# A two-layer AdaLN network on eight cores: the split of the first feed-forward's inner units moved from 10 and 6 to 16 and 0

**Trace summary.** How to read it: one execution, slowest core, us unless ns; L and a number is a source line. 1 busy time by engine, 2 the same in 40 slices (tenths; PEclk the granted TensorE clock), 3 DMA queues, 4 the chain that set the end, 5 groups by cost and what they waited for, 6 DMA issues and landing times.

```text
span 690.2 us, 9275 instructions; the slowest of 8 cores (684.3 to 690.2 us)
## 1 busy us (share of the span) xinstructions
PE 524.4 (76%) x3666; PEld 343.7 (50%) x3666; DVE 481.1 (70%) x820; ACT 274.1 (40%) x341; POOL 270.5 (39%) x186
## 2 busy tenths in 40 slices
PE   3999068999989899997979456646745565698998
PEld 3846045555545576664433143434534343575476
DVE  4157249588888525568686999999999999965001
ACT  1222001334343468645676443333343334154410
POOL 1000031399998001001112787677777667001100
PEclk9999569699999999999995756765588777599999
DMA  8914684000000000000000101001100100000001
GB/s 224 304 50 152 177 250 135 3 2 3 1 4 2 3 2 2 3 0 1 2 1 32 60 31 62 31 30 47 46 31 31 61 30 1 0 1 0 1 15 47
DMA packets 19682, 32.45 MB, mean 47 GB/s; under 512 B 4051, under 2 KB 12755, under 8 KB 19635
## 3 DMA queue, kind: packets, MB, share of 16 engines
q1 hardware_dynamic: 18406, 30.73, 14.5%
q10 hardware_dynamic: 1232, 1.12, 0.5%
HBM read 24.25 MB, written 1.21 MB: 37 GB/s over the span
## 4 chain that ended last, share of the span: by engine, by line
PE 42%; DVE 29%; issue 14%; DMA 5%; ACT 5%; SPq 3%; POOL 0%; DVEq 0%; POOLq 0%; ACTq 0%
DVE arena L1312 10%; DVE arena L1324 9%; PE PS L1553 5%; PE PS L1510 5%; DVE slots L1149 4%; PE PS L1797 4%; PE PS L1807 4%; PE PS L1523 3%; DMA arena<-arena 3%; SPq L511 2%; PE PS L1383 2%; PE PS L1782 2%; DMA arena<-in_WqT 2%; PE PS L1424 2%; PE PS L1657 2%
## 5 line engine op out<-in xcount | busy, mean ns | idle before, releaser
L1757 PE MATMUL PS<-ident,arena 128*128 128x128 f32 x512 | 101.8, 364 | 95.3 <-DVE arena L1324 68.7
L719 POOL TENSOR_TENSOR arena<-arena 128x1024 f32<-128x1024 f32 x64 | 151.6, 2371 | 56.3 <-DVE arena L1324 52.8
L1757 PEld LDWEIGHTS PS<-ident,arena 128*128 128x128 f32 x512 | 82.4, 189 | 127.6 <-DVE arena L1324 59.7
L1324 DVE TENSOR_TENSOR_SCAN arena<-PS,arena 128x1024 f32<-128x1024 f32 x64 | 145.1, 2272 | 0.0
L1149 DVE TENSOR_REDUCE slots<-PS 128x1 f32<-128x512 f32 (+1 forms) x192 | 98.6, 553 | 43.0 <-PE PS L1513 30.3
L918 ACT ACTIVATE PS<-arena,a_neg 128x1024 f32<-128x1024 f32 x64 | 71.5, 1117 | 87.6 <-DVE arena L1324 87.0
L893 ACT ACTIVATE arena<-PS 128x1024 f32<-128x1024 f32 x72 | 73.6, 1024 | 76.6 <-PE PS L1523 56.0
L1312 DVE SCALAR_TENSOR_TENSOR arena<-PS,c_t,arena 128x512 f32<-128x512 f32 x112 | 77.8, 728 | 2.1 <-PE PS L1757 1.7
L1510 PE MATMUL PS<-arena 96*128 96x512 bf16 (+1 forms) x192 | 62.7, 350 | 6.2 <-DVE slots L1149 2.7
L1523 PE MATMUL PS<-arena 99*128 99x128 bf16 x576 | 58.0, 224 | 2.2 <-DMA arena<-n_pieces 1.9
L1553 PE MATMUL PS<-arena 128*32 128x128 f32 x1152 | 53.7, 284 | 0.0
(11 more groups left out here) (237 smaller groups left out, 857.4 us busy)
## 6 DMA issues: line engine op xcount, KB each, us to landing
arena<-b_d SPq DMA_DIRECT2D x16, 512.0 KB, 3.6
arena<-arena SPq DMA_DIRECT2D x24, 256.0 KB
z_first<-in_x SPq DMA_DIRECT2D x2, 512.0 KB, 8.0
arena<-in_WqT SPq DMA_DIRECT2D x1, 1024.0 KB, 12.2
arena<-in_WkT SPq DMA_DIRECT2D x1, 1024.0 KB, 15.1
w_in<-in_WvT SPq DMA_DIRECT2D x1, 1024.0 KB, 17.7
X<-in_L_ffn_W_expT SPq DMA_DIRECT2D x1, 1024.0 KB, 13.7
w_con<-in_L_ffn_W_con SPq DMA_DIRECT2D x1, 1024.0 KB, 9.9
```

The lines of the kernel that those rows point to most:

```text
L719: u_ready.step(pool.tensor_tensor(u_r[n % URING], dtx[:, d], bb[(s + 1) % 2], ALU.mult))
L1324: h_ready.step(V.tensor_tensor_scan(h_r[n % HRING], a_psum[n % 2], u_r[n % URING], 0.0, ALU.mult, ALU.add))
L1757: last = tr(PS[:, TURN_BANKS[n % len(TURN_BANKS)], d * P:(d + 1) * P], h_r[(s * DTL + d) % HRING][:, i * P:(i + 1) * P], ident[:, :])
```

**Old kernel.**

| | before |
|---|---|
| median of 3 runs | 691.6 us (690.85 to 693.91) |
| the profiled execution | 691.98 us, span 690.2 us, slowest core |
| spans of the eight cores | 684.3 to 690.2 us |
| TensorE busy | 524.4 us (76%) |
| VectorE busy | 481.1 us (70%) |
| ScalarE busy | 274.1 us (40%) |
| GpSimd busy | 270.5 us (39%) |

**Task.**

```python
x = L0_attn_x                                   # (8, 1024, 256), one sequence per core
h = layernorm(x) * (1 + ca) + sa                # layer 0: causal attention, 16 heads
x = x + ga * attention(h)
h = layernorm(x) * (1 + cb) + sb
# the first feed-forward: M = 64 channels, each with its own INNER = 16 units
s = h @ Win + bin_                              # (tokens, 64)
r = relu(s[..., None] * W1 + b1)                # (tokens, 64, 16)
g = einsum('btmh,mh->btm', r, W2) + b2          # sum over the 16 units of a channel
x = x + gb * (g @ Wout + bout)
...
x = x + ga1 * selective_scan(layernorm(x) ...)  # layer 1: convolution, 512 channels x 16 states
x = x + gb1 * butterfly_ffn(layernorm(x) ...)   # 1024 hidden, gelu
```

**Change tried.** All sixteen inner units take the way over ScalarE and TensorE. The constant `J_PE` becomes 16, so sixteen diagonal matrices are made on VectorE ahead of it (128 x 128 each), and ScalarE's relus and TensorE's products are placed 0.7 apart in place of 1. VectorE's loop over six units goes with its three buffers, and the eviction of `g0` becomes an addition of `b2` alone.

```diff
--- before.py
+++ after.py
@@ -93,7 +93,7 @@
     V_STEP, V_BANKS, UP_STEPS = 0, (4, 5), (10, 12, 14, 16)
     MADE, SSM_LOADS = 8, 9
 
-    J_PE = J - 6
+    J_PE = J
 
 
     HRING, URING, ABANKS, OUT_BANKS = 7, 4, (4, 6), (4, 5)
@@ -298,9 +298,9 @@
 
 
         front = [[part(first + i * QU, QU) for i in range(7)] for first in (2 * T, at - NT * DI // 2)]
-        s0, g0, g0_v = ([f[n] for f in front] for n in range(3))
+        s0, g0 = ([f[n] for f in front] for n in range(2))
         r0 = [f[3:] for f in front]
-        r0_v = [[part(8 * T + i * QU, QU) for i in range(2)], [path_half[:, i * QU:(i + 1) * QU] for i in range(2)]]
+
 
 
         yg = [part((2 + i) * DI, DI) for i in range(2)]
@@ -828,7 +828,7 @@
                 s0_ready[h].step(A(s0[h], PS[:, FRONT[h][0], 0:QU], ACT.Identity, bias=bin2))
                 wait(s0_ready[h], 1)
                 for j in range(J_PE):
-                    yield place(h, 24 + j)
+                    yield place(h, 24 + 0.7 * j)
                     if j >= 4:
                         wait(r0_used[h], j - 3)
                     r0_ready[h].step(A(r0[h][j % 4], s0[h], ACT.Relu, bias=b1[:, j:j + 1], scale=w1[:, j:j + 1]))
@@ -1215,20 +1215,9 @@
                 yield place(h, 10)
                 norm_half(1, h)
 
-                for j in range(J_PE, J):
-                    yield place(h, 24 + 2 * (j - J_PE))
-                    wait(s0_ready[h], 1)
-                    r, g = r0_v[h][j % 2], g0_v[h]
-                    own_(V.tensor_scalar(r, s0[h], w1[:, j:j + 1], b1[:, j:j + 1], ALU.mult, ALU.add))
-                    if j == J_PE:
-                        own_(V.tensor_scalar(g, r, 0.0, w2[:, j:j + 1], ALU.max, ALU.mult))
-                    else:
-                        own_(V.tensor_scalar(r, r, 0.0, w2[:, j:j + 1], ALU.max, ALU.mult))
-                        own_(V.tensor_tensor(g, g, r, ALU.add))
                 yield place(h, 36)
                 wait(r0_used[h], J_PE)
-                g0_ready[h].step(V.scalar_tensor_tensor(out=g0[h], in0=PS[:, FRONT[h][1], 0:QU], scalar=b2, in1=g0_v[h],
-                                                        op0=ALU.add, op1=ALU.add))
+                g0_ready[h].step(V.tensor_scalar(g0[h], PS[:, FRONT[h][1], 0:QU], b2, None, ALU.add))
                 yield place(h, 39)
                 wait(x_biased[h], 1)
                 residuals(h, ffn0_psum[h], ffn0_added[h], X)
@@ -1607,7 +1596,7 @@
                                   start=(k == 0), stop=(k == CT - 1))
                 s0_psum[h].step(last)
                 for j in range(J_PE):
-                    yield place(h, 25 + j)
+                    yield place(h, 25 + 0.7 * j)
                     wait(r0_ready[h], j + 1)
                     r0_used[h].step(mm(PS[:, FRONT[h][1], 0:QU], diag_w2[:, j], r0[h][j % 4],
                                        start=(j == 0), stop=(j == J_PE - 1)))
```

**Predicted.** The prediction took TensorE to bound the kernel where the change acts. It summed 2.9 us for the first half and 2.2 us for the second to 5.1 us, and predicted 696.5 us, from 693.0 to 700.0.

**Outcome.** New time over old: 1.0089, so slower.

The changed kernel took 699.1 us (median of 7 runs, 697.2 to 731.0) beside 693.5 us for the kernel before (7 runs, 690.9 to 715.6); executions that one die disturbed are in these medians and not in the ratio. The ratio is 1.0089, with a 95% interval of 1.0062 to 1.0115: slower by about 6.2 us (0.0089 of 691.6), 4.3 to 8.0 by the interval. The profiled execution has a span of 697.3 us on its slowest core.

The account below looks back on a forecast made before the run.

Parts of the forecast that it names:

- The way and the place: Both halves' feed-forward, where TensorE bounds the kernel: the change makes it slower, chance 0.68.
- both terms of the sum: Delay on the path: 2.9 us in the first half's feed-forward and 2.2 us in the second half's.
- VectorE's work was free: Feed-forward of both halves: VectorE's products are off the path; about 7 us of each half leaves VectorE.
- The first half's term: First half's feed-forward beside attention: each unit lengthens a step by a relu or a product, 6 x 0.48 = 2.9 us.
- The second half's term: Second half's feed-forward: TensorE gets 6 x 0.47 = 2.8 us more, partly into its gaps, estimated at 2.2 us.
- The set-up of six more diagonal matrices: Made where the attention waits for other engines, at no cost.
- The other side: TensorE's waits swallow most added products, second half's delay falls into slack before the states: 692.5 us; faster 0.07, within 0.5% 0.25.

**Why the prediction was right, and where its sizes were off.**

The kernel became 0.9% slower (ratio 1.0089, 1.0062 to 1.0115). The forecast was 696.5 us, from a sum of 5.1 us (696.7 by the sum alone); over the 691.6 us of before that is a ratio of 1.0071, inside the interval. The way and the place were right; both terms of the sum were too small. The two stretches named below grew by 7.2 us together where 5.1 was forecast, and that the forecast still lies inside the interval is in part owed to the interval's width (4.3 to 8.0 us).

**Main cause.** Six units in each half moved from VectorE, which the path did not wait for, to TensorE, whose work sets when the feed-forward's output product can start in both places, and to ScalarE, for which TensorE waits in the first. The first half's stretch, from the s0 eviction to the attention's last exponential, went from 22.9 to 27.3 us, the second half's, from the s0 eviction to the residual addition, from 11.2 to 14.0 us, on all eight cores alike; with the second half put back to ten and six units its stretch was 11.3 us again. With the products of the six units left out the two stretches were 22.3 and 11.5 us, so the products carry most of it.

**VectorE's work was free: right.** It has 13 us less to do (467.6 beside 481.1 us busy), and none of it shows as time. In the first half it had sat idle before the g0 addition; in the second TensorE reached the output product only after VectorE's chain had ended. This holds for the six units. VectorE's normalization behind the first half's output product is on the path: the last exponential came 8.1 us after the start of the output product in every kernel.

The Trainium skill, "ScalarE: Activation LUTs", section "Rules for kernel authors", advises VectorE for relu because there it is up to about three times faster per element in bf16. No run here has this relu in bf16. In fp32 a relu with its scale and bias took 0.50 us on ScalarE (nine in 4.54 us); on VectorE one pass was shorter, but the unit takes two of them, 0.41 + 0.35 us, the second of which also applies w2. So the rate was not the reason here; these six units were better kept on VectorE because its time was idle.

**The first half's term: right in kind, too small.** It was put at 6 x 0.48 = 2.9 us, a relu or a product per unit. It measured 4.4 us, because a step of the attention pays for both, the product's work and a wait for its relu. The parts, from the stretch's lengths:

| first half's stretch, us | length | step to it |
|---|---|---|
| before | 22.9 | |
| sixteen units 0.7 places apart, without the products of six | 22.3 | -0.6 |
| their products, without their relus | 25.8 | +3.5 |
| the whole change | 27.3 | +1.5 |

The 3.5 us are six products, 2.8 us at 0.47 us each, and the 0.58 us for which the output product now waits for the g0 eviction. They show in three places: one step of the attention grows from 1.65 to 2.52 us with two products more, the next from 1.13 to 2.51 us with three, and the last product with that wait adds 1.28 us. The 1.5 us are two steps that grow again from 2.51 to 3.24 us, since the products wait for relus that stand behind an exponential on ScalarE. The -0.6 us fit the closer spacing of the first ten units: TensorE waits for a relu in three steps there (0.26, 0.40 and 0.40 us idle) and in four before (0.26 and three times 0.40), but the spacing alone was not tried. With the same work and the products placed one step behind their relus the stretch was 25.2 us and the ratio to before 1.0035 (1.0006 to 1.0064). The wait is thus a matter of order, the products are not. Part of that ratio may be TensorE's clock: between the two stretches that kernel took 25.3 us at a granted clock of 1.00 on most cores, the changed one 26.7 us, with a granted clock of 0.50 for 3 us on its slowest core.

**The second half's term: 2.2 us forecast, 2.8 us measured.** It was expected that a part of the products would fit into TensorE's gaps. None did: 6 x 0.47 = 2.8 us came in full. From the first of the half's products to the end of the output product TensorE was busy for all of 9.39 us before and for all of 12.21 us after. Its gap of 1.22 us lies ahead of the first product, where it waits for the first relu, so no product can go there. Leaving out the six relus left the stretch at 14.1 us, leaving out the six products brought it to 11.5.

**The set-up of six more diagonal matrices: free, as forecast.** The first half's stretch starts at 269.8 us in the median of the cores, before and after. VectorE made all sixteen in 3.21 us and then stood idle for 4.21 us.

**The other side: no slack.** The strongest case against was that TensorE's waits or slack ahead of the states would swallow the delay. In the first half TensorE's waits grew instead, and in the second it had none behind the first product. The stretch from the second half's end to the first state product is 48.0 us before and after in the median of the cores, so the delay arrived at the states.

**What to carry to other kernels.**

Work taken from an engine that the path doesn't wait for gains nothing, however much of it there is; ask first what the receiving engines do in that very stretch. Where two engines work in turn within a step, count the product and the wait apart: leaving out only the producers and then only the consumers shows each. Placing consumers one step behind their producers takes the wait away, not the work, and what hangs on the last consumer comes a step later. Where two kernels differ in a stretch that the change does not touch, look at the granted clock there first.

**What the hardware showed that was not expected.**

ScalarE's queue of exponentials did not bound a step whose products read earlier exponentials (the kernel keeps four): with the products of six units left out, one step of TensorE took 1.13 us while ScalarE had 2.6 us of relus and exponential (1.00 + 1.58) for it, and ScalarE caught up with five exponentials in 5.00 us afterwards. That shows it for this step, not for a longer row of them.

After an idle time of the same length TensorE's clock was not the same: behind 2.90 us it was granted 0.50 (1.2 GHz) for 3 us in the changed kernel, behind 2.89 us 1.00 (2.4 GHz) in the kernel with its products a step later. What decides between the two stays open.
